# Attention and routed experts on one core: where GpSimd's transfers stand between the mask steps, and how the last stage adds rows

## Chip, cores and metric

One Trainium2 chip, one core. The metric is the device time of one execution of the whole program, in microseconds (us); of the kernel before, three runs were made. The output is compared with a JAX reference in float32.

## What is computed

Four sequences (B = 4) of T = 2048 tokens with 256 features. A causal attention with 16 query heads of width 16 in 4 groups (four query heads share one key and value head), rotary positions, an output projection, the residual and a layer norm. Then a mixture of experts: each token goes to 6 of 32 experts, weighted, and to a shared expert; residual and layer norm again.

```python
scores = jnp.einsum('bhtd,bhsd->bhts', q, k) / scale
scores = jnp.where(causal, scores, -jnp.inf)
attn = jnp.einsum('bhts,bhsd->bhtd', jax.nn.softmax(scores, axis=-1), v)
x = _layernorm(x + attn_out @ Wo + bo)
...
h = _relu2(jnp.einsum('th,eih->tei', x, up_w)) * combine[:, :, None]
moe_out = jnp.einsum('tei,ehi->th', h, down_w)
shared = _relu2(x @ shared_up_w.T) @ shared_down_w.T
x = _layernorm(x + moe_out + shared)
```

## The kernel before, in words

The four sequences, called batch 0 to 3 here, go one after the other through `project` (queries, keys, values), `attend` (attention), `route` (output projection, norm, the experts' scores) and `shared` (shared expert, slots of the tokens). A token's row is then sent, once for each of its 6 experts, to a slot in HBM (`x_slots`); `routed` runs the experts over the slots and stores a row of results per slot (`y_slots`); and for each token its 6 result rows are fetched and added to `acc`, its residual in SBUF. Sending and adding are indirect transfers that GpSimd issues, each with 128 rows and a column of `slot` as its indices, 96 sends (`SENDS` = 16 blocks of tokens x 6) and 96 adds for a batch. An add is a gather from `y_slots` with `compute_op=ALU.add` straight into `acc`.

They are spread over later stages. In `attend`, GpSimd has `splits` (72 small operations on expert weights, batch 0), `sends` of batch b-1 (batches 1, 2, 3) and `adds` of batch b-2 (batches 2, 3), the sends ahead of the adds. `routed` carries further sends and adds, and batch 3's adds stand in a stage of their own, `last`.

**The steps of `attend`.** The work is cut into 16 chunks, each a group g and a quarter J of the queries (512 of them), in the order `CHUNKS` with J = 0, 0, 1, 2, 3, 3, 2, 3, 2, 3, 2, 1, 1, 1, 0, 0; they are called chunk 0 to 15 here. A chunk has 4 (J + 1) steps, one for each 128 keys; there are 160. The last four steps of a chunk lie on the diagonal: of them a part must be masked. For a step k TensorE makes the scores in two pairs of heads (L600), ScalarE takes the exponentials into `pt[k % 4]` (L680), on a diagonal step GpSimd masks 128 columns of it (`affine_select`, L750), and TensorE multiplies with the values (L615) two steps later: `values(k - 2)` stands between the two pairs of scores of step k, and on a diagonal step it waits for the mask. Between them TensorE makes, by a plan written beforehand, the products (L574, L578) whose maxima VectorE takes (L777). 96 of the 160 steps are free of a mask, 64 are not. I call these free steps and mask steps.

GpSimd's program goes through all 160 steps. On a mask step it waits for the exponentials of that step and masks; then, on any step, it issues the share of jobs that belongs to it. The order on GpSimd is thus fixed, and a mask stands behind all the jobs of the steps ahead of it; on free steps GpSimd waits for nothing.

**The last stage** (`last`, L1436 on): SyncE loads `acc` from HBM (L1449), GpSimd waits for it and issues 96 adds (L1460), of which each waits for the one four before it (`s_added[t]`, the same rows of `acc`). The adds go by groups of 24, four blocks of 128 tokens with six each. VectorE waits for a group, then takes its statistics (L1415, L1418), ScalarE a root (L1404), VectorE scales (L1425), SyncE stores (L1431).

Of the kernel before, what the change touches and what calls it, by code (L numbers as in the profile page):

```python
# [7 lines left out]
B, T, D = 4, 2048, 256  # L8
# [5 lines left out]
NGR, EPG, TOPG, TOPK = 8, 4, 4, 6  # L14
EPS = 1e-5
P = 128
# [3 lines left out]
TPC = CH // P  # L20
# [21 lines left out]
SENDS = NT * TOPK  # L42
# [2 lines left out]
PIECES = NX // PIECE  # L45
SPLITS = 6 * PIECES

FIRST, LIMIT, RATE, CARRY = 8, 96, 1.35, 800
VALUES = "values"
ORDER = ((0, 0.35), (VALUES, 0.6), (1, 1.0))  # L50
# [2 lines left out]
def layer(nc, x, xt, wqkv, bqkv, wo, bo, gate, ebias, up, down, rope_cos, rope_sin,  # L53
# [11 lines left out]
    with ctx:  # L65
# [17 lines left out]


        s_sent, *s_added = sems(ctx, "sent", *(f"added{n}" for n in range(TPC)))
        s_ld0, s_ld1, s_st0, s_st1 = sems(ctx, "w_in0", "w_in1", "w_out0", "w_out1")

        qkv_w = sb("qkv_w", [P, C, 2, QKV], f16)
# [94 lines left out]
        for b in range(B):  # L183
# [10 lines left out]
            with w_ctx:  # L194
# [12 lines left out]
                if b == B - 1:  # L207
                    routed(nc, sb, pb, sems, retire, b, w_all, attn, x_row, slot, tile_e[b % 2], x_slots, y_slots,
                           acc, acc_dram, id16, out, s_sent, s_added)
        last(nc, sb, pb, sems, retire, slot, y_slots, acc, acc_dram, out, s_added)  # L210


def w_v(ap, width):
# [207 lines left out]
def attend(nc, sb, pb, sems, retire, b, qs, ks, vs, attn, id32, id16, idb, fut,  # L421
# [79 lines left out]
    with ph:  # L501
# [39 lines left out]
        with ph2:  # L541
# [147 lines left out]
            @block.gpsimd  # L689
            def _(pool):  # L690
                def pieces(n):
                    e0 = n * PIECE
                    nc.gpsimd.dma_start(w_in[n % 2][:, 0, :].rearrange("p (e c i) -> p e c i", e=PIECE, c=C), up[:, e0:e0 + PIECE, :, :]).then_inc(s_ld[n % 2], 16)
                    nc.gpsimd.dma_start(w_in[n % 2][:, 1, :].rearrange("p (e i) -> p e i", e=PIECE), down[:, e0:e0 + PIECE, :]).then_inc(s_ld[n % 2], 16)

                def split(n):
                    piece, at = divmod(n, 6)
                    kind, op = divmod(at, 3)
                    src = w_in[piece % 2][:, kind, :]
                    if kind == 0:  # L700
                        src = src.rearrange("p (e c i) -> p e c i", e=PIECE, c=C)
                        dst = w_out[piece % 2][:, :, 0:4 * FI].rearrange("p e (c s i) -> p e c s i", c=C, s=2)
                        hi, lo = dst[:, :, :, 0, :], dst[:, :, :, 1, :]
                    else:
                        src = src.rearrange("p (e i) -> p e i", e=PIECE)
                        hi, lo = w_out[piece % 2][:, :, 4 * FI:4 * FI + D], w_out[piece % 2][:, :, 4 * FI + D:WROW]
                    if at == 0:
                        pool.wait_ge(s_ld[piece % 2], 32 * (piece // 2 + 1))
                        if piece >= 2:
                            pool.wait_ge(s_st[piece % 2], 16 * (piece // 2))  # L710
                    if op:
                        pool.wait_ge(s_spl, n)
                    if op == 0:
                        nc.gpsimd.tensor_scalar(src, src, W_DN if kind else W_UP, None, ALU.mult).then_inc(s_spl, 1)
                    elif op == 1:
                        nc.gpsimd.tensor_copy(hi, src).then_inc(s_spl, 1)
                    else:
                        nc.gpsimd.tensor_tensor(lo, src, hi, ALU.subtract).then_inc(s_spl, 1)
                    if at == 5:
                        pool.wait_ge(s_spl, n + 1)  # L720
                        nc.gpsimd.dma_start(w_dram[:, piece * PIECE:(piece + 1) * PIECE, :], w_out[piece % 2][:, :, :]).then_inc(s_st[piece % 2], 16)
                        if piece + 2 < PIECES:
                            pieces(piece + 2)

                def send(n):
                    i, k = divmod(n, TOPK)
                    nc.gpsimd.indirect_dma_start(x_slots[(b - 1) % 2], bass.IndirectOffsetOnAxis(slot[(b - 1) % 2][:, i, k:k + 1], 0),  # L727
                                                 xr[:, i, :], None).then_inc(s_sent, 16)

                def add(n):  # L730
                    i, k, t = adding(n)
                    if n == 0:
                        pool.wait_ge(s_acc, 16)
                    if n >= TPC:
                        pool.wait_ge(s_added[t], 16 * ((b - 2) * SENDS // TPC + n // TPC))
                    nc.gpsimd.indirect_dma_start(acc[:, i * D:(i + 1) * D], None, y_slots[b % 2],  # L736
                                                 bass.IndirectOffsetOnAxis(slot[b % 2][:, i, k:k + 1], 0),
                                                 compute_op=ALU.add).then_inc(s_added[t], 16)

                if splits:  # L740
                    nc.gpsimd.memset(empty[:, :], 0.0).then_inc(s_set, 1)
                    pieces(0)
                    pieces(1)
                jobs = splits + sends + adds
                for k, (c, j) in enumerate(steps):
                    if j >= TPC * QCH[c]:
                        r = first_query(k)
                        pool.wait_ge(s_ex, score_at[k, HPG // 2 - 1] + 1)
                        dg = pt[k % NP][:, :, r:r + P]
                        nc.gpsimd.affine_select(out=dg, in_=dg, compare_op=ALU.is_ge, fill=0.0, base=0,  # L750
                                                pattern=[[0, HPG], [1, P]], channel_multiplier=-1).then_inc(s_msk, 1)
                    for n in range(jobs * k // len(steps), jobs * (k + 1) // len(steps)):
                        if n < splits:
                            split(n)
                        elif n < splits + sends:
                            send(n - splits)
                        else:
                            add(n - splits - sends)
                if splits:
                    for n in range(2):  # L760
                        pool.wait_ge(s_st[n], 16 * PIECES // 2)
                if sends:
                    pool.wait_ge(s_sent, 16 * SENDS * b)
                if adds:
                    for t in range(TPC):
                        pool.wait_ge(s_added[t], 16 * (b - 1) * SENDS // TPC)
# [614 lines left out]
class Norm:  # L1381
# [22 lines left out]
            self.nc.scalar.activation(self.sd[:, n * TPC:(n + 1) * TPC], self.mv[:, n * TPC:(n + 1) * TPC, 1],  # L1404
                                      mybir.ActivationFunctionType.Sqrt, bias=self.eps[:, :]).then_inc(self.s_sd, 1)

    def normalise(self, dve, s_added):
        V = self.nc.vector
        for n in range(NC + 1):
            if n < NC:  # L1410
                if s_added is not None:
                    for t in range(TPC):
                        dve.wait_ge(s_added[t], 16 * (self.b * SENDS // TPC + TOPK * (n + 1)))  # L1413
                for i in range(n * TPC, (n + 1) * TPC):
                    V.bn_stats(self.st[:, i, :], self.accv[:, i, :]).then_inc(self.s_st, 1)  # L1415
                for i in range(n * TPC, (n + 1) * TPC):
                    dve.wait_ge(self.s_st, i + 1)
                    V.bn_aggr(self.mv[:, i, :], self.st[:, i, :]).then_inc(self.s_mv, 1)  # L1418
            if n >= 1:
                m = n - 1  # L1420
                dve.wait_ge(self.s_sd, m + 1)
                V.reciprocal(self.rstd[:, m * TPC:(m + 1) * TPC], self.sd[:, m * TPC:(m + 1) * TPC]).then_inc(self.s_rs, 1)  # L1422
                dve.wait_ge(self.s_rs, m + 1)
                for i in range(m * TPC, (m + 1) * TPC):
                    V.tensor_scalar(self.accv[:, i, :], self.accv[:, i, :], self.mv[:, i, 0:1], self.rstd[:, i:i + 1],  # L1425
                                    ALU.subtract, ALU.mult).then_inc(self.s_n, 1)
# [5 lines left out]
        sp.wait_ge(self.s_out, 16 * NC)  # L1432


def last(nc, sb, pb, sems, retire, slot, y_slots, acc, acc_dram, out, s_added):


    b = B - 1
    ph = ExitStack()
    with ph:  # L1440
        s_acc, = sems(ph, "l_acc")
        norm = Norm(nc, sb, sems, ph, "ln", acc, out, b)
        ph2 = ExitStack()
        with ph2:  # L1444
# [7 lines left out]
            @block.gpsimd  # L1452
            def _(pool):
                norm.constants()
                pool.wait_ge(s_acc, 16)
                for n in range(SENDS):
                    i, k, t = adding(n)
                    if n >= TPC:
                        pool.wait_ge(s_added[t], 16 * (b * SENDS // TPC + n // TPC))
                    nc.gpsimd.indirect_dma_start(acc[:, i * D:(i + 1) * D], None, y_slots[b % 2],  # L1460
                                                 bass.IndirectOffsetOnAxis(slot[b % 2][:, i, k:k + 1], 0),
                                                 compute_op=ALU.add).then_inc(s_added[t], 16)

            @block.scalar
            def _(act):
# [1 line left out]

            @block.vector
            def _(dve):
                norm.normalise(dve, s_added)  # L1470
        retire([s_acc] + norm.S)


# [54 lines left out]
```

## Time and profile before

| | before |
|---|---|
| median of 3 runs | 3629.24 us (3626.36 to 3630.48) |
| profiled execution | 3634.83 us, span of its core 3632.6 us |
| TensorE matmul busy | 2669.8 us (73%) |
| VectorE busy | 2562.0 us (71%) |
| GpSimd busy | 1963.0 us (54%) |
| ScalarE busy | 1834.7 us (51%) |
| mean granted TensorE clock | 0.855 |
| last stage (no TensorE work in it) | from 3436.4 us to the end at 3632.6 us |

A row gives the engines by their short names: PE is TensorE's matmuls, PEld its weight loads, DVE VectorE, ACT ScalarE, POOL GpSimd, SPq the transfers that SyncE issues. The busy time of an indirect transfer is the time that GpSimd spends on issuing it, not the time until its rows have landed. L12 is line 12 of the kernel before.

### The profile page before, as it was taken

Reading aid. Unit: us, or ns where it says so; the run is one execution under the profiler, and the core shown is the slowest. Engines: PE = TensorE matmul, PEld = TensorE weight load, DVE = VectorE, ACT = ScalarE, POOL = GpSimd, SP = SyncE. Lnnn points to the kernel's source line nnn. Section 1 sums busy time; section 2 is a strip of 40 time slices with the busy share of each in tenths; the row PEclk is TensorE's granted clock in tenths of the full one; section 3 lists DMA queues with packets and bytes.
Section 4 is the critical chain, followed back from the end, with each engine's and each line's share of the span. In section 5 each row is a group of like instructions: output and inputs, shape, how many; then the busy total and the mean of one; then the engine's idle time right before and its main releaser. Section 6 shows DMA issues by size and latency. Waiting matters only on the chain. (4 is left out here: it accounts for less than half of the span.)

```text
span 3632.6 us, 66525 instructions
## 1 busy us (share of the span) xinstructions
PE 2669.8 (73%) x23052; PEld 1299.4 (36%) x23052; DVE 2562.0 (71%) x5727; ACT 1834.7 (51%) x2933; POOL 1963.0 (54%) x1911
## 2 busy tenths in 40 slices
PE   5999987599997866699987767489898666466300
PEld 3222334322232565322232566322232455355200
DVE  6889845788993587889883578788884559577400
ACT  3467673346776345447665346446666335333200
POOL 5233345522324634435578535434578568599687
PEclk8689898768998999779897899778999899798755
DMA  1323333100001367111244367211144458688655
GB/s 63 118 105 114 131 133 136 52 24 32 37 33 43 131 208 207 53 43 73 62 58 61 128 193 213 88 47 64 58 62 59 140 166 263 222 190 200 167 76 82
DMA packets 251198, 393.62 MB, mean 108 GB/s; under 512 B 20976, under 2 KB 219888, under 8 KB 247792
## 3 DMA queue, kind: packets, MB, share of 16 engines
q1 hardware_dynamic: 173488, 263.50, 22.1%
q0 software_dynamic: 77376, 125.88, 15.5%
q8 instruction: 184, 3.01, 0.4%
q14 instruction: 150, 1.23, 0.1%
HBM read 201.08 MB, written 187.70 MB: 107 GB/s over the span
## 5 line engine op out<-in xcount | busy, mean ns | idle before, releaser
L777 DVE TENSOR_REDUCE mxp<-mx 128x1 f32<-128x512 f32 (+3 forms) x2560 | 1392.6, 604 | 232.5 <-PE mx L574 112.5
L680 ACT ACTIVATE pt<-sc 128x1024 f32<-128x1024 f32 (+3 forms) x1280 | 1096.4, 894 | 642.7 <-PE sc L600 636.9
L574 PE MATMUL mx<-ks,qs 48*128 48x512 f16 (+3 forms) x2560 | 842.3, 393 | 87.7 <-DVE mxp L777 56.6
L615 PE MATMUL pv<-pt,vs 128*32 128x512 f32 (+3 forms) x5120 | 662.1, 592 | 57.7 <-POOL pt L750 56.0
L750 POOL TENSOR_SCALAR_AFFINE_SELECT pt<-pt 128x512 f32<-128x512 f32 x256 | 196.4, 768 | 897.5 <-ACT pt L680 896.2
L600 PE MATMUL sc<-qs,ks 50*128 50x512 f16 (+3 forms) x2560 | 630.4, 375 | 46.7 <-ACT pt L680 29.2
L1350 DVE COPY wt<-w_all 128x1024 f16 x512 | 434.6, 867 | 130.4 <-issue 102.0
L574 PEld LDWEIGHTS mx<-ks,qs 48*128 48x128 f16 x2560 | 210.1, 96 | 810.5 <-DVE mxp L777 721.2
L1272 PE MATMUL o<-wt,hh 128*128 128x256 f16 x1024 | 193.6, 291 | 188.1 <-POOL hl L1332 188.1
L736 POOL DMA_INDIRECT acc<-y_slots,slot x192 | 298.6, 1555 | 48.2 <-issue 48.2
L727 POOL DMA_INDIRECT x_slots<-x_row,slot x288 | 278.4, 967 | 73.7 <-issue 73.7
L1326 POOL TENSOR_TENSOR h<-r 128x512 f32<-128x512 f32 x128 | 159.9, 1249 | 251.1 <-DVE r L1373 250.5
L578 PE MATMUL mx<-fut,idb 64*128 64x128 bf16 (+1 forms) x2048 | 270.1, 225 | 0.0
L1290 ACT ACTIVATE hh<-h 128x512 f16<-128x512 f32 x128 | 80.6, 630 | 370.8 <-POOL h L1326 370.8
L600 PEld LDWEIGHTS sc<-qs,ks 50*128 50x128 f16 x2560 | 176.4, 97 | 186.8 <-ACT pt L680 110.3
L1241 PE MATMUL px<-id,attn 128*128 128x128 f16 x2048 | 150.5, 232 | 105.9 <-DMA attn<-x_slots 52.0
L578 PEld LDWEIGHTS mx<-fut,idb 64*128 64x128 bf16 x2048 | 195.0, 106 | 81.2 <-issue 37.0
L1298 ACT ACTIVATE ys<-o,wc 128x256 f32<-128x256 f32 x512 | 198.7, 471 | 13.1 <-PE o L1272 13.1
L1260 PE MATMUL z<-xt,wt 128*128 128x128 f16 x3072 | 199.9, 223 | 1.1 <-issue 1.1
L1260 PEld LDWEIGHTS z<-xt,wt 128*128 128x128 f16 x3072 | 184.8, 101 | 2.3 <-DVE xt L1366 1.8
L1241 PEld LDWEIGHTS px<-id,attn 128*128 128x128 f16 x2048 | 131.8, 105 | 135.0 <-issue 81.0
L615 PEld LDWEIGHTS pv<-pt,vs 128*32 128x32 f32 x5120 | 105.0, 112 | 203.1 <-POOL pt L750 86.9
(164 smaller groups left out, 3818.9 us busy)
## 6 DMA issues: line engine op xcount, KB each, us to landing
attn<-x_slots SPq DMA_DIRECT2D x128, 576.0 KB, 4.9
y_slots<-ys SPq DMA_DIRECT2D x128, 512.0 KB
x_slots<-empty SPq DMA_DIRECT2D x64, 576.0 KB, 4.9
w_all<-w_dram SPq DMA_DIRECT2D x16, 2304.0 KB, 19.8
w_dram<-w_out POOLq DMA_DIRECT2D x12, 768.0 KB, 4.0
xs<-xt SPq DMA_DIRECT2D x16, 512.0 KB, 4.3
xin<-x SPq DMA_DIRECT2D x16, 512.0 KB, 6.0
acc_dram<-x SPq DMA_DIRECT2D x4, 2048.0 KB, 6.2
```

Source lines behind the costliest of these rows:

```text
L574: mm = nc.tensor.matmul(mx[at % NMX][:, 0:w], qs[lo:lo + M_ROW, q0:q0 + P], ks[lo:lo + M_ROW, kcol(c) + c0:kcol(c) + c0 + w], start=True, ...
L578: mm = nc.tensor.matmul(mx[at % NMX][:, w - P + half * HALF:w], idb[lo:lo + HALF, half, :], fut[lo:lo + HALF, half, half * HALF:P], start= ...
L600: mm = nc.tensor.matmul(sc[at % NSC][:, par, 0:CH - r], ks[lo:lo + M_ROW + 2, kcol(c) + j * P:kcol(c) + (j + 1) * P], qs[lo:lo + M_ROW + 2 ...
L615: mm = nc.tensor.matmul(pv[32 * h:32 * h + 32, r:CH], vs[:, QGR[c], j, :], pt[k % NP][:, h, r:CH], start=(j == 0), stop=(k in ends), tile_ ...
L680: nc.scalar.activation(pt[k % NP][:, 2 * pair:2 * pair + 2, r:CH], sc[at % NSC][:, :, 0:CH - r], ACT.Exp, scale=DH ** -0.5).then_inc(s_ex, 1)
L727: nc.gpsimd.indirect_dma_start(x_slots[(b - 1) % 2], bass.IndirectOffsetOnAxis(slot[(b - 1) % 2][:, i, k:k + 1], 0), xr[:, i, :], None).th ...
L736: nc.gpsimd.indirect_dma_start(acc[:, i * D:(i + 1) * D], None, y_slots[b % 2], bass.IndirectOffsetOnAxis(slot[b % 2][:, i, k:k + 1], 0), ...
L777: nc.vector.reduce_max(mxp[c % 2][:, piece, col:col + 1], mx[at % NMX][:, 0:w], AX.X).then_inc(s_red, 1)
L1241: mm = nc.tensor.transpose(px[q // 2][:, q % 2 * CH + t * P:q % 2 * CH + (t + 1) * P], xh_[:, g % NXG, t, q * P:(q + 1) * P], id16[:, :])
L1260: mm = nc.tensor.matmul(z[g % 2][:, t * P:(t + 1) * P], w[:, c, wh, :], xt_[g % 2][:, xh * C + c, t * P:(t + 1) * P], start=(k == 0), stop ...
L1298: nc.scalar.activation(ys[d % NYS][:, t, :], o[d % 2][t // 2][:, t % 2 * D:(t % 2 + 1) * D], ACT.Copy, scale=wc[:, d * TPC + t:d * TPC + t ...
L1350: nc.vector.tensor_copy(wt[n % NW][:, :], w_all[:, bass.ds(expert[n], 1), :].rearrange("p o c -> p (o c)")).then_inc(s_wt, 1)
```

## The change

In `attend`, jobs are spread by a count of free steps alone: `sum(free[:k])` of 96 takes the place of k of 160. A mask step gets no job. In `last`, the 96 transfers are plain gathers into twelve buffers `yg`; GpSimd no longer waits for `acc`, and from the thirteenth on it waits until VectorE has added the row block that used the buffer before. VectorE adds each buffer to `acc` (`total`), 24 additions ahead of the statistics of a group.

```diff
+NYG = 12
 ...
+                free = [j < TPC * QCH[c] for c, j in steps]
 ...
-                    for n in range(jobs * k // len(steps), jobs * (k + 1) // len(steps)):
+                    for n in range(jobs * sum(free[:k]) // sum(free), jobs * sum(free[:k + 1]) // sum(free)):
 ...
-    def normalise(self, dve, s_added):
+    def normalise(self, dve, s_added, total=None):
 ...
-                if s_added is not None:
+                if total is not None:
+                    for m in range(n * TPC * TOPK, (n + 1) * TPC * TOPK):
+                        total(m)
+                    dve.wait_ge(s_added, (n + 1) * TPC * TOPK)
+                elif s_added is not None:
 ...
+        yg = sb("yg", [P, NYG, D], mybir.dt.float32, ph)
 ...
-                pool.wait_ge(s_acc, 16)
                 for n in range(SENDS):
                     i, k, t = adding(n)
-                    if n >= TPC:
-                        pool.wait_ge(s_added[t], 16 * (b * SENDS // TPC + n // TPC))
-                    nc.gpsimd.indirect_dma_start(acc[:, i * D:(i + 1) * D], None, y_slots[b % 2],
-                                                 bass.IndirectOffsetOnAxis(slot[b % 2][:, i, k:k + 1], 0),
-                                                 compute_op=ALU.add).then_inc(s_added[t], 16)
+                    if n >= NYG:
+                        pool.wait_ge(s_sum, n - NYG + 1)
+                    nc.gpsimd.indirect_dma_start(yg[:, n % NYG, :], None, y_slots[b % 2],
+                                                 bass.IndirectOffsetOnAxis(slot[b % 2][:, i, k:k + 1], 0)).then_inc(s_got[n % NYG], 16)
 ...
+                def total(n):
+                    if n == 0:
+                        dve.wait_ge(s_acc, 16)
+                    dve.wait_ge(s_got[n % NYG], 16 * (n // NYG + 1))
+                    if n >= TPC:
+                        dve.wait_ge(s_sum, n - TPC + 1)
+                    at = adding(n)[0] * D
+                    nc.vector.tensor_tensor(acc[:, at:at + D], acc[:, at:at + D], yg[:, n % NYG, :], ALU.add).then_inc(s_sum, 1)
```

How this moves GpSimd's instructions, in batch 3, before, from chunk 6's last mask on (L750 is a mask, L727 a send, L736 an add; x11 is eleven in a row):

```order
L750 AFFINE_SELECT pt_16<-pt_16 128x4x128
L727 DMA x_slots<-x_row,slot_0 16384x288 x11
L736 DMA acc<-y_slots,slot_0 128x256 x4
L750 AFFINE_SELECT pt_16<-pt_16 128x4x128
L736 DMA acc<-y_slots,slot_0 128x256 x2
L750 AFFINE_SELECT pt_16<-pt_16 128x4x128
L736 DMA acc<-y_slots,slot_0 128x256
L750 AFFINE_SELECT pt_16<-pt_16 128x4x128
L736 DMA acc<-y_slots,slot_0 128x256
L750 AFFINE_SELECT pt_16<-pt_16 128x4x128
L736 DMA acc<-y_slots,slot_0 128x256 x11
```

The same place in the changed kernel, from the four masks of chunk 6 to the end of `attend` (L755 is the mask, L731 the send, L740 the add):

```order
L755 AFFINE_SELECT pt_16<-pt_16 128x4x128 x4
L731 DMA x_slots<-x_row,slot_0 16384x288 x8
L740 DMA acc<-y_slots,slot_0 128x256 x16
L755 AFFINE_SELECT pt_16<-pt_16 128x4x128 x4
L740 DMA acc<-y_slots,slot_0 128x256 x16
L755 AFFINE_SELECT pt_16<-pt_16 128x4x128 x4
L740 DMA acc<-y_slots,slot_0 128x256 x24
L755 AFFINE_SELECT pt_16<-pt_16 128x4x128 x4
L740 DMA acc<-y_slots,slot_0 128x256 x16
L755 AFFINE_SELECT pt_16<-pt_16 128x4x128 x4
L740 DMA acc<-y_slots,slot_0 128x256 x8
```

Before, one or two jobs stand between any two masks of a chunk; now the four masks of a chunk follow each other, and the jobs stand in one run ahead of them: ahead of chunks 7 to 13 these are 8 sends with 16 adds, then 16, 24, 16, 8, 8 and 8 adds. Chunks 14 and 15 have none (L755 x12 ends the stage). Batch 2 has the same order. Batch 1 has sends alone, half as many in each run.

On GpSimd in the last stage, before:

```order
L1398 MEMSET n_eps 128x1
L1460 DMA acc<-y_slots,slot_0 128x256 x96
```

and changed:

```order
L1403 MEMSET n_eps 128x1
L1469 DMA yg<-y_slots,slot_0 128x256 x96
```

The count stays at 96, and the destination is a buffer in place of `acc`.

## Rows read from the trace of the kernel before

**Rows 1.** The page: busy time, and GpSimd's busy tenths in 40 slices.
```profile
PE 2669.8 (73%) x23052; PEld 1299.4 (36%) x23052; DVE 2562.0 (71%) x5727; ACT 1834.7 (51%) x2933; POOL 1963.0 (54%) x1911
...
POOL 5233345522324634435578535434578568599687
```

**Rows 2.** Timeline of GpSimd (start us, us, row), start of the last stage.
```profile
3436.40 0.10 POOL L1398 MEMSET n_eps<- 128x1 f32 x1 [13.53 <-POOLq L118]
3444.36 1.55 POOL L1460 DMA_INDIRECT acc<-y_slots,slot  x1 [7.86 <-DMA acc<-acc_dram]
```

**Rows 3.** L1460 by source line: durations in ns, starts, who waited for whom.
```profile
L1460 POOL DMA_INDIRECT acc<-y_slots,slot x96: 1546/1546/1565, 3444.4 to 3620.2; - x96
...
  DVE n_st L1415: 183.4, 4
```

**Rows 4.** Chain of waits, its end (start us, us, what).
```profile
3620.22 3.83 DMA acc<-y_slots,slot
3624.18 1.41 DVE n_st L1415 x4
```

**Rows 5.** Groups by line: busy us, mean ns | idle before, releaser.
```profile
L736 POOL DMA_INDIRECT acc<-y_slots,slot x192 | 298.6, 1555 | 48.2 <-issue 48.2
L727 POOL DMA_INDIRECT x_slots<-x_row,slot x288 | 278.4, 967 | 73.7 <-issue 73.7
```

**Rows 6.** Stretch 3480 to 3520 us: busy by engine, granted clock, DMA share, GB/s.
```profile
3480.00:3520.00 40.00, 0.00 (x0) 0.00 (x0) 1.68 (x8) 0.30 (x1) 33.58 (x22) 0.50 0.52 72
```

**Rows 7.** VectorE with two SBUF inputs (L410), and adds in routed (L1316), ns min/median/max.
```profile
L410 DVE TENSOR_TENSOR rot<-rc,rs x64: 478/878/2384, 23.1 to 2344.3; 128x320 f32<-128x320 f32 x64
L1316 POOL DMA_INDIRECT acc<-y_slots,slot x96: 1537/1557/1835, 3178.7 to 3421.2; - x96
```

**Rows 8.** L750 by source line, batches 0 to 3, with TensorE's waits in 0 and 1.
```profile
L750 POOL TENSOR_SCALAR_AFFINE_SELECT pt<-pt x64: 624/635/655, 93.0 to 540.9; 128x512 f32<-128x512 f32 x64
...
  PE pv L615: 8.7, 9
L750 POOL TENSOR_SCALAR_AFFINE_SELECT pt<-pt x64: 625/634/652, 732.9 to 1165.3; 128x512 f32<-128x512 f32 x64
...
  PE pv L615: 1.6, 4
L750 POOL TENSOR_SCALAR_AFFINE_SELECT pt<-pt x64: 624/648/1252, 1530.9 to 1990.9; 128x512 f32<-128x512 f32 x64
...
L750 POOL TENSOR_SCALAR_AFFINE_SELECT pt<-pt x64: 625/647/1269, 2368.1 to 2825.6; 128x512 f32<-128x512 f32 x64
```

**Rows 9.** Timeline of GpSimd, batch 1: first mask of chunks 7 to 13.
```profile
988.38 0.63 POOL L750 TENSOR_SCALAR_AFFINE_SELECT pt<-pt 128x512 f32<-128x512 f32 x1 [24.51 <-ACT pt L680]
1017.53 0.63 POOL L750 TENSOR_SCALAR_AFFINE_SELECT pt<-pt 128x512 f32<-128x512 f32 x1 [16.80 <-ACT pt L680]
1058.50 0.63 POOL L750 TENSOR_SCALAR_AFFINE_SELECT pt<-pt 128x512 f32<-128x512 f32 x1 [23.86 <-ACT pt L680]
1090.14 0.63 POOL L750 TENSOR_SCALAR_AFFINE_SELECT pt<-pt 128x512 f32<-128x512 f32 x1 [18.99 <-ACT pt L680]
1109.90 0.63 POOL L750 TENSOR_SCALAR_AFFINE_SELECT pt<-pt 128x512 f32<-128x512 f32 x1 [8.40 <-ACT pt L680]
1129.51 0.63 POOL L750 TENSOR_SCALAR_AFFINE_SELECT pt<-pt 128x512 f32<-128x512 f32 x1 [8.55 <-ACT pt L680]
1143.54 0.63 POOL L750 TENSOR_SCALAR_AFFINE_SELECT pt<-pt 128x512 f32<-128x512 f32 x1 [5.97 <-ACT pt L680]
```

**Rows 10.** Timeline of TensorE's values (L615): batch 1, chunk 7; batch 3, chunk 7.
```profile
989.91 1.06 PE L615 MATMUL pv<-pt,vs 128*32 128x512 f32 x8
...
2630.89 0.85 PE L615 MATMUL pv<-pt,vs 128*32 128x384 f32 x8 [1.82 <-POOL pt L750]
```

**Rows 11.** Stretch just after that wait, columns as in rows 6.
```profile
2630.00:2640.00 10.00, 8.95 (x59) 2.70 (x59) 6.68 (x12) 5.76 (x7) 8.90 (x9) 0.59 0.40 56
```

**Rows 12.** Timeline of SyncE: first transfer after attend, batches 1 to 3.
```profile
1177.33 2.04 SPq L859 DMA_DIRECT2D xin<-x  x4
...
2004.63 1.50 SPq L859 DMA_DIRECT2D xin<-x  x3
...
2839.29 0.94 SPq L859 DMA_DIRECT2D xin<-x  x2
```

More of the change, by code:

```diff
@@ L85, in layer @@
         s_sent, *s_added = sems(ctx, "sent", *(f"added{n}" for n in range(TPC)))
+        s_got = sems(ctx, *(f"got{n}" for n in range(NYG)))
         s_ld0, s_ld1, s_st0, s_st1 = sems(ctx, "w_in0", "w_in1", "w_out0", "w_out1")
@@ L209, in layer @@
                            acc, acc_dram, id16, out, s_sent, s_added)
-        last(nc, sb, pb, sems, retire, slot, y_slots, acc, acc_dram, out, s_added)
+        last(nc, sb, pb, sems, retire, slot, y_slots, acc, acc_dram, out, s_got)
 def w_v(ap, width):
@@ L1432, in store, with last @@
         sp.wait_ge(self.s_out, 16 * NC)
-def last(nc, sb, pb, sems, retire, slot, y_slots, acc, acc_dram, out, s_added):
+def last(nc, sb, pb, sems, retire, slot, y_slots, acc, acc_dram, out, s_got):
     b = B - 1
@@ L1440, in last @@
     with ph:
-        s_acc, = sems(ph, "l_acc")
+        s_acc, s_sum = sems(ph, "l_acc", "l_sum")
+        yg = sb("yg", [P, NYG, D], mybir.dt.float32, ph)
         norm = Norm(nc, sb, sems, ph, "ln", acc, out, b)
@@ L1469, in _ @@
             def _(dve):
-                norm.normalise(dve, s_added)
-        retire([s_acc] + norm.S)
+                def total(n):
[6 more added lines that the diff above has]
+                    nc.vector.tensor_tensor(acc[:, at:at + D], acc[:, at:at + D], yg[:, n % NYG, :], ALU.add).then_inc(s_sum, 1)
+                norm.normalise(dve, s_sum, total)
+        retire([s_acc, s_sum] + norm.S)
 def kernel(**inputs):
```

## Prediction

> **What bounds the kernel.** I read the page first: no engine is busy for more than three quarters of the span, so each stage has to be read by itself, and GpSimd's 40 slices end in 8 and 7 tenths where nothing but the last stage runs [rows 1]. Then the chain of waits from its end. It runs back over GpSimd's 96 adds: the first was issued at 3444.36, 7.86 us late because it waited for `acc` [rows 2], the last at 3620.22, which is (3620.2 - 3444.4) / 95 = 1.85 us from one to the next, 1.55 of issuing and 0.30 between [rows 3]. VectorE waited 183.4 us for them [rows 3]. So the last stage is GpSimd's issuing and nothing else. An add lands 3.83 us after the last issue began [rows 4], and an add waits for the fourth before it, issued 7.4 us earlier, so that wait never shows. The transfer engines are half busy [rows 6].
>
> In `attend` I went by source line to the masks. From the first mask to the last, batch 1 (sends alone) takes 432.4 us, batches 2 and 3 (sends and adds) 460.0 and 457.5, batch 0 (splits) 447.9 [rows 8]. Batches 2 and 3 are 27.6 and 25.1 us longer than batch 1 with the same attention. TensorE's own waits for a mask are 8.7 us in batch 0 and 1.6 in batch 1 [rows 8]. An instance in batch 3 is the second mask of chunk 7, behind two adds: TensorE waits 1.82 us for it [rows 10]. So mask steps are held up by jobs between masks, and that is what the first part removes.
>
> **Last stage, term by term.**
> - Start: GpSimd is ready at 3436.5 [rows 2] and no longer waits for `acc`; first gather at 3436.7. VectorE takes the wait over, in front of its first addition; by 3444.3 seven of the twelve buffers are full and it catches up. GpSimd waits for nothing.
> - Price of a gather. The trace has no plain gather. Nearest rows: a plain indirect send, 967 ns and 73.7 / 288 = 0.26 us before it, at most 0.30, 1.27 together; and an accumulating gather, 1555 ns, 1.85 together [rows 5]. They differ in two things, direction and accumulation. I take 1.27, because the descriptors of 128 rows are the same work either way while accumulating adds work per row; 1.85 stays as the upper bound.
> - The last gather is then issued at 3436.7 + 95 x 1.27 = 3557.4. Landing: 3.83 us for an accumulating one [rows 4], less its 0.58 longer issue, so 3.3. VectorE's addition 0.4 to 0.9 (below), taken at 0.5. Behind it the statistics, root, scaling and store stand as before, from 3624.18 [rows 4] to 3632.6, 8.4 us. End: 3569.6. Gain **63.0 us**.
> - VectorE's 96 additions are new. The nearest row is a two-input operation of 320 columns, 478 ns at its fastest, 878 in the median, where GpSimd computes beside it [rows 7]. At 0.88 they are 84 us, at 0.48 46 us, beside 121 us of issuing: hidden, with 3.4 us for a group's statistics and scaling covered by the twelve buffers, which hold 15 us of gathers. Without that cover the additions would be the bound. The row shows such an operation stretched by a busy GpSimd. The Trainium skill, SBUF — State Buffer, section Who interferes with whom, says that a VectorE instruction with two SBUF inputs and a GpSimd instruction that reads SBUF exclude each other, the later one waiting for the whole of the earlier. By it each gather, if issuing one counts as such a read, could be held for an addition; that is a rival below. The copies of `routed` do not stretch an add's issue, 1557 ns there against 1546 in the last stage where VectorE is nearly idle [rows 3, 7], but they have one SBUF input.
>
> **Attend, term by term.**
> - Batches 0 and 1 lose the waits between masks: 8.7 and 1.6 [rows 8], gain **10.3 us**. A run of jobs ahead of a chunk is covered there: in batch 1 up to 12 sends are 15 us, where 8 sends left 24.51 us of idle time ahead of chunk 7 [rows 9]; of splits up to 9 stand where 5 or 6 stood.
> - Batches 2 and 3. Without jobs between masks they would be as long as batch 1: gain 27.6 + 25.1 = 52.7. But the jobs come back as one run ahead of a chunk's first mask. How much room is there? In batch 1, GpSimd's idle time ahead of the first mask plus the sends that it had issued in the same window (8, 5, 8, 5, 3, 3, 3 for chunks 7 to 13, each 1.27): 24.51 + 10.2 = 34.7, then 23.2, 34.0, 25.3, 12.2, 12.4 and 9.8 us [rows 9]. What now stands there: 8 sends and 16 adds, 10.2 + 16 x 1.86 = 40.0 us; then 29.8, 44.6, 29.8, 14.9, 14.9, 14.9. The first mask is late by 5.3, 6.6, 10.6, 4.5, 2.7, 2.5 and 5.1, **37.3 us** for a batch. Of this TensorE can take little elsewhere: its values for that step begin at 989.91, 0.9 us after the mask of 988.38 with its 0.63 us has ended [rows 9, 10]. 37.3 - 7 x 0.9 = 31.0. Chunks 2 to 6 have sends only, 24 of them being 30.5 us where 34.7 fit. So batch 2 changes by 31.0 - 27.6 = +3.4, batch 3 by 31.0 - 25.1 = +5.9: **+9.3 us**. The change moves the wait; it does not remove it.
> - TensorE's queue behind that wait holds scores and products for maxima too, so ScalarE and VectorE stand still with it.
> - Clock. In the ten microseconds from the 1.82 us wait on, the mean granted clock was 0.59, between the levels of 1.2 and 2.4 GHz [rows 11]. That can cost 0 to 4.1 us. Seven waits of 2 to 10 us will each bring such a fall. Some 6 of the 10 us lie in mask steps, the rest in free steps where GpSimd sets the pace anyway: 0 to 2.5 us each, I take 1.25. 14 x 1.25 = **+17.5**.
> - Against it: while TensorE waits, VectorE empties its three buffers, which may give back up to 1 us each time, 0 to 14 us in all. I take nothing.
> - End of the stage. From the last mask to the next stage's first transfer it is 12.0 us in batch 1, 13.7 in batches 2 and 3 [rows 8, 12], whose last adds stand behind the last mask. Now they stand before chunk 13: gain **3.4**.
> - Attend together: -10.3 + 9.3 + 17.5 - 3.4 = +13.1 us, slower.
>
> **Sum.** -63.0 + 13.1 = -49.9 us. The profiled execution took 3634.83, 5.6 above the median of the runs; the saving is laid on the median: 3629.2 - 49.9 = **3579 us**.
>
> **Rivals.**
> - Cheap stalls. The clock costs nothing and VectorE gives back its 14 us: 3579 - 17.5 - 14 = 3548. For: VectorE is as busy as TensorE in `attend`, so that neither sets the pace alone. Against: it needs VectorE to be behind at each of the seven places, and a clock that has no price although TensorE is the busiest engine [rows 1].
> - Dear stalls. Clock at 2.5 a time and a somewhat dearer gather (1.35): 3579 + 17.5 + 7.6 = 3604.
> - All waits vanish, adds are hidden: 3629.2 - 63.0 - 10.3 - 52.7 - 3.4 = 3500. The rows of idle time speak against it: 29.8 us do not fit where 23.2 are.
> - The gather costs what the accumulating one costs, as it goes the same way from HBM: the last stage then gains only the start. The stage before, from 3436.7 on, less what is not issuing afterwards is 195.9 - 12.2 = 183.7 us; 183.7 - 95 x 1.85 = 7.9, and 3629.2 - 7.9 + 13.1 = 3634, no change that can be told.
> - **Slower:** additions and gathers take turns. Place: the last stage, GpSimd's issue against VectorE's addition. Price: 1.27 + 0.88 = 2.15 us a pair [rows 5, 7], 183.7 - 204.3 = -20.6, so 3629.2 + 20.6 + 13.1 = 3663. It decides from 95 x = 183.7 - 13.1 on, at 1.80 us a gather. The skill's page named above would make this of a gather that counts as a read. Against it: a gather reads only 128 indices, and the adds of `routed` were not held up by busy VectorE [rows 7].
>
> **Chances.** Forecast's mechanisms near their middle (3560 to 3597) 0.60, cheap stalls 0.14, dear ones 0.12, gather at the accumulating price 0.06, taking turns 0.04, all waits gone 0.04. The range 3550 to 3605 holds the first and most of the next two. Within 0.2% (7 us, about what a measurement of this kernel can tell from no change) only the fourth: 0.06; slower 0.04; faster 0.90.
>
> **What would show it.** Last stage: gathers 1.27 us apart, no idle time of GpSimd on VectorE, 130 to 136 us from GpSimd's start to the end. Batches 2 and 3: no idle time of GpSimd ahead of the first masks of chunks 7 to 13, waits of TensorE on them of 2 to 10 us, some 31 us a batch, none between a chunk's masks; first to last mask 470 us or more. Batch 1 some 431, batch 0 near 439. Wrong would be: gathers at 1.5 us or more; batches 2 and 3 shorter than before; additions of 0.9 us with GpSimd waiting.

## The result, and the profile after

The changed kernel takes 3527.4 us (median of 4 runs, 3525.6 to 3528.7) against 3629.9 for the kernel before: a ratio of 0.9715, 95% interval 0.9698 to 0.9732. That is 102 us, where 50 were forecast, and it lies below the range of 3550 to 3605. The direction was right; twice the gain was there. The span of the profiled execution went from 3632.6 to 3526.5 us, 106 less.

The page of the changed kernel, its busy times and the two rows on masks and on TensorE's values (its lines are counted in the changed file: L755 is the mask that was L750, L619 was L615, L740 and L731 are the add and the send):

```profile
span 3526.5 us, 66706 instructions
...
PE 2647.5 (75%) x23052; PEld 1296.5 (37%) x23052; DVE 2596.5 (74%) x5823; ACT 1830.1 (52%) x2933; POOL 1903.4 (54%) x1911
...
L619 PE MATMUL pv<-pt,vs 128*32 128x512 f32 (+3 forms) x5120 | 654.9, 586 | 52.4 <-POOL pt L755 49.3
...
L755 POOL TENSOR_SCALAR_AFFINE_SELECT pt<-pt 128x512 f32<-128x512 f32 x256 | 170.0, 692 | 853.4 <-ACT pt L684 853.2
...
L740 POOL DMA_INDIRECT acc<-y_slots,slot x192 | 296.8, 1546 | 56.6 <-issue 56.6
```

VectorE is busy 34 us longer, with 96 additions of 0.43 us more to do. TensorE still waits 49.3 us for masks, in place of 56.0; the same row before was:

```profile
L615 PE MATMUL pv<-pt,vs 128*32 128x512 f32 (+3 forms) x5120 | 662.1, 592 | 57.7 <-POOL pt L750 56.0 <-ACT ot L668 1.2
```

**Last stage.** GpSimd's gathers by source line, and below them VectorE's additions (ns min/median/max, first and last start, who waited for whom):

```profile
L1469 POOL DMA_INDIRECT yg<-y_slots,slot x96: 942/946/1009, 3396.0 to 3514.9; - x96
its engine sat idle before it (us, times) until:
  issue: 28.3, 92
  DVE acc L1485: 1.2, 4
...
DMA to landing us min/median/max: 2.6/2.7/7.4
L1485 DVE TENSOR_TENSOR acc<-acc,yg x96: 393/426/456, 3404.0 to 3517.6; 128x256 f32<-128x256 f32 x96
its engine sat idle before it (us, times) until:
  DMA yg<-y_slots,slot: 65.9, 82
  DMA acc<-acc_dram: 12.6, 1
```

A gather is issued in 946 ns where the accumulating one took 1546 [rows 3], and one follows the other after (3514.9 - 3396.0) / 95 = 1.25 us. The additions take 0.43 us, and GpSimd waited for them 1.2 us in all. VectorE waits for the gathers now. The stage lasts from 3395.3 to 3526.5, 131 us in place of 196.

**Attend, batches 0 and 3.** By source line, the masks of the changed kernel in batches 0 and 3:

```profile
L755 POOL TENSOR_SCALAR_AFFINE_SELECT pt<-pt x64: 634/634/640, 92.6 to 526.0; 128x512 f32<-128x512 f32 x64
...
  PE pv L619: 0.6, 1
...
L755 POOL TENSOR_SCALAR_AFFINE_SELECT pt<-pt x64: 629/634/1233, 2331.0 to 2793.0; 128x512 f32<-128x512 f32 x64
...
  PE pv L619: 24.3, 7
```

The waits between masks are gone in batch 0, and from first to last mask it is 433.4 us long in place of 447.9 [rows 8]. The 0.6 us left is TensorE's wait for the last mask of the stage, which every batch has. Batch 3 has as much waiting as before, 24.3 us for 23.6. Before it was in 22 pieces:

```profile
L750 POOL TENSOR_SCALAR_AFFINE_SELECT pt<-pt x64: 625/647/1269, 2368.1 to 2825.6; 128x512 f32<-128x512 f32 x64
...
  PE pv L615: 23.6, 22
```

Now it is in seven: the 0.6 us at the last mask, and six waits, 23.7 us together, at the first mask of chunks 7, 8, 9, 10, 12 and 13. In the timeline of TensorE:

```profile
2591.16 1.94 PE L619 MATMUL pv<-pt,vs 128*32 128x512 f32 x8 [4.25 <-POOL pt L755]
...
2627.37 1.49 PE L619 MATMUL pv<-pt,vs 128*32 128x512 f32 x8 [2.76 <-POOL pt L755]
...
2677.77 1.94 PE L619 MATMUL pv<-pt,vs 128*32 128x512 f32 x8 [8.71 <-POOL pt L755]
...
2713.73 1.94 PE L619 MATMUL pv<-pt,vs 128*32 128x512 f32 x8 [2.21 <-POOL pt L755]
...
2754.82 1.07 PE L619 MATMUL pv<-pt,vs 128*32 128x512 f32 x8 [0.81 <-POOL pt L755]
...
2773.65 1.93 PE L619 MATMUL pv<-pt,vs 128*32 128x512 f32 x8 [4.96 <-POOL pt L755]
```

The bracket holds the wait. On GpSimd the cause stands right in front; here the end of the 24 adds ahead of chunk 9, and two masks at once:

```profile
2675.51 1.55 POOL L740 DMA_INDIRECT acc<-y_slots,slot  x1 [0.30 <-issue]
2676.49 1.81 POOL L755 TENSOR_SCALAR_AFFINE_SELECT pt<-pt 128x512 f32<-128x512 f32 x2
```

The mask has no idle time before it, so GpSimd did not wait for the exponentials: it came late itself. At chunk 11 the first mask has no idle time before it either, but no wait of TensorE stands there.

**Where the 106 us went.** Four kinds of stretches, in the spans of both kernels. "Attend" is from the start of its first product for a maximum to the start of its last division; "gap" from there to the next stage's first transfer.

| | before | after | change | forecast |
|---|---|---|---|---|
| attend, batch 0 | 469.4 | 454.9 | -14.5 | -8.7 |
| attend, batch 1 | 453.8 | 450.3 | -3.5 | -1.6 |
| attend, batches 2 and 3 | 482.3 + 480.2 | 480.8 + 483.4 | +1.7 | +26.8 |
| gaps behind attend | 7.3 + 9.2 + 9.9 + 9.5 | 1.6 + 6.5 + 4.1 + 4.2 | -19.6 | -3.4 |
| last stage | 196.2 | 131.2 | -65.0 | -63.0 |
| everything else | | | -5 | 0 |

The gaps are the row that I had hardly looked at. In the trace, the end of batch 0's attend before, on GpSimd, VectorE and SyncE:

```profile
540.91 0.63 POOL L750 TENSOR_SCALAR_AFFINE_SELECT pt<-pt 128x512 f32<-128x512 f32 x1 [0.84 <-ACT pt L680]
541.51 1.64 POOL L718 TENSOR_TENSOR w_out<-w_in,w_out 128x768 f16<-128x768 f32 x1
...
543.45 0.62 POOL L721 DMA_DIRECT2D w_dram<-w_out  x1 [0.30 <-POOL w_out L718]
543.73 0.42 DVE L802 TENSOR_TENSOR attn<-mx,rec 128x256 f32<-128x256 f32 x1
551.03 2.25 SPq L859 DMA_DIRECT2D xin<-x  x4
```

and in the changed kernel:

```profile
528.86 0.42 DVE L807 TENSOR_TENSOR attn<-mx,rec 128x256 f32<-128x256 f32 x1
530.45 3.05 SPq L864 DMA_DIRECT2D xin<-x  x4
```

Before, batch 0's last split and its transfer were issued behind the last mask. GpSimd's program ends `attend` with a wait for the landing of all that it issued, and only then comes to the barrier between the stages. The transfer landed 3.6 us after its start, at 547.1, and the next stage began 4.0 us later still: the landing is a part of the gap, not all of it.

### The profile page after: what moved, and what is told of

Same layout as the page of the kernel before. It is cut to its first block and busy times, and to the rows that moved or that the text cites. A ratio compares the mean times of both kernels' runs of the same rounds, so it can differ in the third digit from the quotient of the medians.

```text
span 3526.5 us, 66706 instructions
## 1 busy us (share of the span) xinstructions
PE 2647.5 (75%) x23052; PEld 1296.5 (37%) x23052; DVE 2596.5 (74%) x5823; ACT 1830.1 (52%) x2933; POOL 1903.4 (54%) x1911
## 3 DMA queue, kind: packets, MB, share of 16 engines
q0 software_dynamic: 68160, 125.88, 14.5%
q14 instruction: 152, 1.25, 0.1%
## 5 line engine op out<-in xcount | busy, mean ns | idle before, releaser
L619 PE MATMUL pv<-pt,vs 128*32 128x512 f32 (+3 forms) x5120 | 654.9, 586 | 52.4 <-POOL pt L755 49.3
L755 POOL TENSOR_SCALAR_AFFINE_SELECT pt<-pt 128x512 f32<-128x512 f32 x256 | 170.0, 692 | 853.4 <-ACT pt L684 853.2
L740 POOL DMA_INDIRECT acc<-y_slots,slot x192 | 296.8, 1546 | 56.6 <-issue 56.6
L731 POOL DMA_INDIRECT x_slots<-x_row,slot x288 | 277.9, 965 | 84.3 <-issue 84.3
L1337 POOL TENSOR_TENSOR hl<-h,hh 128x512 f16<-128x512 f32 x128 | 176.6, 1381 | 0.0
```

What stands on the lines that cost most here:

```text
L619: mm = nc.tensor.matmul(pv[32 * h:32 * h + 32, r:CH], vs[:, QGR[c], j, :], pt[k % NP][:, h, r:CH], start=(j == 0), stop=(k in ends), tile_ ...
```

## The experiments

Each is compared with the kernel before on the same chip. Lengths of stages are from each run's trace.

**One part at a time.** `e1_attend_only` is the kernel before with the first part of the change alone, `e2_last_only` with the second alone.

```diff
-                    for n in range(jobs * k // len(steps), jobs * (k + 1) // len(steps)):
+                    for n in range(jobs * sum(free[:k]) // sum(free), jobs * sum(free[:k + 1]) // sum(free)):
```

> The jobs of attend on free steps, the last stage as before. Theory (the parts are additive, and what I under-counted lies in and around attend): the four attend stages together lose about 16 us, the gaps between attend and the next stage about 20 us, other stages about 4, so 3630 - 40 = 3590 us. The reckoning of the prediction would have 3630 + 13 = 3643 us. If the gaps behind attend shrink only by the 3.4 us of the prediction: 3606 us.

Measured: 3598.0 us, ratio 0.9899 (0.9882 to 0.9916), 36.7 us less than before. The gaps are 1.6, 6.5, 4.1 and 4.1 us; attend is 455.9, 454.8, 480.5 and 481.6.

> The last stage with gathers into twelve buffers, attend as before. Theory: the last stage takes 130.5 us in place of 196, so 3630 - 65.5 = 3564 us, and the gaps behind attend stay at 7.3, 9.2, 9.9 and 9.5 us. If the shorter gaps came from something else than the order of jobs in attend (semaphores, code), they would shrink here too, by about 20 us, to 3545 us.

Measured: 3566.6 us, ratio 0.9818 (0.9794 to 0.9842), 68.1 us less. The gaps stay at 7.3, 9.0, 10.2 and 10.2 us. The two parts make 36.7 + 68.1 = 105 us together, the whole change: within what the runs can tell, they do not touch each other. The first part is worth 37 us, where the forecast had it cost 13. Some 20 of the 37 us are the gaps; batches 2 and 3 together are as long as before (962.1 us for 962.5).

**Are the late masks the adds' doing?** `e3_plain_adds` takes the addition out of the transfers of attend.

```diff
                     nc.gpsimd.indirect_dma_start(acc[:, i * D:(i + 1) * D], None, y_slots[b % 2],
-                                                 bass.IndirectOffsetOnAxis(slot[b % 2][:, i, k:k + 1], 0),
-                                                 compute_op=ALU.add).then_inc(s_added[t], 16)
+                                                 bass.IndirectOffsetOnAxis(slot[b % 2][:, i, k:k + 1], 0)).then_inc(s_added[t], 16)
```

> The changed kernel, but the 96 transfers of attend in batches 2 and 3 are plain gathers into acc, without the addition, each at 1.25 in place of 1.86 us. (acc is overwritten in place of being added to: that part of the result is left out.) Theory (late masks come from a run of adds longer than the window): the longest run is 24 x 1.25 = 30 us in a window of 39, so no TensorE wait on a late mask, and batches 2 and 3 are as long as batch 1 from first to last mask, 429 us in place of 459 and 462: 3527 - 63 = 3464 us. Rival (only the waits of 24 us a batch go, the rest is something else of batches 2 and 3): 3527 - 48 = 3479 us. If the extra length is not the adds' doing: 3527 us.

Measured: 3471.6 us, ratio 0.9558 (0.9540 to 0.9576). From first to last mask batches 2 and 3 take 425.0 and 429.1 us, as long as batch 1 (426.3), with 0.6 us of waits each. By source line, batch 3 of this kernel:

```profile
L754 POOL TENSOR_SCALAR_AFFINE_SELECT pt<-pt x64: 632/637/644, 2299.7 to 2728.8; 128x512 f32<-128x512 f32 x64
...
  PE pv L619: 0.6, 1
```

So what batches 2 and 3 are longer than batch 1 in the changed kernel (30 and 33 us) goes with the adds, and that is more than the 24 us of waits: some 8 us a batch go with them. The edit also takes the accumulation away, so that the length of the runs is at work is shown only together with the next run. The time of the whole lies between the theory and its first rival: from first to last mask the two batches lost 67 us, and 5 came back in their gaps, 6.5 us each in place of 4.1 and 4.2.

**The same jobs, dealt out to fit.** `e4_fitted_windows` keeps every add and send, and gives each window as many as it has time for.

```diff
+ROOM = [0, 0, 25.0, 35.8, 33.6, 34.2, 23.5, 34.2, 23.5, 38.3, 28.1, 12.6, 13.3, 9.2, 0, 0]
...
+                    cost = [1.27] * sends + [1.86] * adds
...
+                        target += sum(cost) * ROOM[c] / sum(ROOM)
+                        while count < jobs and spent + cost[count] <= target + 0.5:
+                            spent, count = spent + cost[count], count + 1
...
+                    for n in range(upto_k[k], upto_k[k + 1]):
```

> The changed kernel with the same jobs, in batches 2 and 3 dealt out by the time that each window between masks has room for (1.27 us a send, 1.86 us an add): ahead of chunks 2 to 13 19, 27, 26 sends, 24 sends and 1 add, then 12, 18, 12, 20, 15, 6, 7, 5 adds. Sum 300 us of jobs in 311 us of windows. Theory: no late mask, batches 2 and 3 about 430 us, 3527 - 60 = 3467 us. Rival (a window filled to 97% is late by chance in several places): 3490 us.

Measured: 3472.8 us, ratio 0.9556 (0.9530 to 0.9582). Its masks in batch 3, by source line:

```profile
L771 POOL TENSOR_SCALAR_AFFINE_SELECT pt<-pt x64: 630/634/636, 2302.4 to 2735.6; 128x512 f32<-128x512 f32 x64
its engine sat idle before it (us, times) until:
  ACT pt L685: 116.9, 64
who waited for it (us, times):
...
  PE pv L620: 0.6, 1
```

All 64 masks wait for their exponentials and none for GpSimd, with the same GpSimd work as in the changed kernel (1905 us busy for 1903). In batch 2, 62 of 64 do, and one late mask costs TensorE 1.2 us. From first to last mask the two batches take 431.7 and 433.2 us, as long as this run's batch 1 (433.0). This version beats both kernels: 162 us below the one before in its own runs.

**Does a late mask belong to its run of jobs, or to its chunk?** `e8_adds_first` lets the adds go ahead of the sends, so that the long runs stand elsewhere.

```diff
-                        elif n < splits + sends:
-                            send(n - splits)
-                        else:
-                            add(n - splits - sends)
+                        elif n < splits + adds:
+                            add(n - splits)
+                        else:
+                            send(n - splits - adds)
```

> The changed kernel with the adds ahead of the sends in attend of batches 2 and 3, the same counts in each run of jobs. Theory (TensorE waits where, and only where, a run of jobs is longer than its window): runs of adds now stand ahead of chunks 2 to 7. 14.9 us in 26 and 29.8 in 36 fit; 44.6 in 34, 44.6 in 34 and 29.8 in 24 don't: three waits on masks in a batch, of some 10, 9.5 and 5.5 us, at chunks 4, 5 and 6, none above 0.5 us at chunks 7 to 13, 25 us a batch as against 24 now. If the length of batches 2 and 3 came from the late chunks themselves, these would still wait there. Gap behind attend: if the kind of the last transfers sets its 4.1 or 6.5 us, batches 2 and 3 now have 6.5 like batch 1; if the amount of jobs sets it, 4.1. Time 3527 + 2 to + 8, 3532 us.

Measured: 3531.6 us, ratio 0.9721 (0.9702 to 0.9740). Batch 3 has 20.9 us of waits: 8.49 at chunk 4, 8.27 at chunk 5, 3.5 at chunk 6, and 0.6 elsewhere; at chunks 7 to 13 it has none. Batch 2 has 17.9 us: 8.66, 5.48 and 2.86 at chunks 4, 5 and 6, 0.24 at chunk 13, and the 0.6. The waits moved with the runs of adds. In TensorE's timeline of batch 3:

```profile
2487.28 1.94 PE L619 MATMUL pv<-pt,vs 128*32 128x512 f32 x8 [8.49 <-POOL pt L755]
...
2538.00 1.94 PE L619 MATMUL pv<-pt,vs 128*32 128x512 f32 x8 [8.27 <-POOL pt L755]
```

Each of the three waits is smaller than reckoned, by 1.2 to 2.0 us in batch 3 and by 1.3 to 4.0 in batch 2. In the changed kernel it is less even: of the seven waits that the prediction reckoned at 4.4, 5.7, 9.7, 3.6, 1.8, 1.6 and 4.2 us, TensorE had 4.25, 2.76, 8.71, 2.21, none, 0.81 and 4.96 in batch 3.

**The gap behind attend.** `e6_one_job_behind` puts one job of each batch, its last, behind the last mask again.

```diff
+                    upto_k = [min(jobs - 1, jobs * sum(free[:x]) // sum(free)) if x < len(steps) else jobs for x in (k, k + 1)]
+                    for n in range(*upto_k if jobs else (0, 0)):
```

> The changed kernel, with the last job of each batch's attend behind its last mask. Theory (the gap behind attend is set by the last transfer, which ends after VectorE): the gaps grow back from 1.5, 6.5, 4.1, 4.2 us to about 7.3, 9.2, 9 and 9 us, all four stages else as long as now: 3527 + 17 to 19 = 3545 us. Rival (the gap came from the whole backlog of jobs between the last masks): one job changes them by less than 1 us each: 3528 us.

Measured: 3542.7 us, ratio 0.9745 (0.9716 to 0.9774), some 15 us above the changed kernel. The gaps are 7.3, 9.2, 8.4 and 8.4 us. One job brings back 16.9 of the 19.6 us: it is the job that stands last, not the backlog. In batches 2 and 3, where 2.7 us are missing, two adds stood behind the last mask before.

**What a gather's issue costs.** `e5_accumulate_to_buffers` has the last stage's gathers accumulate into their buffers.

```diff
+                nc.gpsimd.memset(yg[:, :, :], 0.0).then_inc(s_zero, 1)
...
-                                                 bass.IndirectOffsetOnAxis(slot[b % 2][:, i, k:k + 1], 0)).then_inc(s_got[n % NYG], 16)
+                                                 bass.IndirectOffsetOnAxis(slot[b % 2][:, i, k:k + 1], 0),
+                                                 compute_op=ALU.add).then_inc(s_got[n % NYG], 16)
```

> The changed kernel, with the 96 gathers of the last stage accumulating into their (once zeroed) buffers in place of overwriting them. (From the thirteenth on a buffer holds more than its row block, so the last batch's sums are not the reference's.) It holds the direction HBM to SBUF, the buffers and VectorE's additions fixed and brings back the accumulation alone. Theory (the 0.6 us are the accumulation's): issue 1.55 us, 1.85 from one to the next, last stage longer by 95 x 0.60 = 57 us and some 3 us for zeroing: 3587 us. Rival (the price belonged to acc as destination or to the waits on added): 3527 to 3530 us.

Measured: 3586.8 us in two runs, ratio 0.9867 (0.9836 to 0.9897). The same stage by source line:

```profile
L1471 POOL DMA_INDIRECT yg<-y_slots,slot x96: 1555/1555/2338, 3394.4 to 3573.0; - x96
...
DMA to landing us min/median/max: 3.6/3.8/5.8
```

For a gather of 128 rows the accumulation costs 0.61 us of issue and 1.1 us of landing, and the issue is as dear into a buffer as into `acc` (1555 and 1546 ns). A plain gather and a plain send cost nearly the same issue, 946 and 967 ns. That settles the one price that the trace before had not shown.

**How many buffers.** `e7_two_buffers` sets `NYG = 2`.

> The changed kernel with 2 buffers in place of 12 in the last stage. Theory (twelve buffers hide landing, 2.7 us, and addition, 0.43): with two, a gather waits for the addition of the one two before it, (2.7 + 0.43 + some 0.2) / 2 = 1.65 us each in place of 1.25, last stage longer by 38 us: 3565 us. If GpSimd's issue alone sets the pace at any number of buffers: 3527 us.

Measured: 3585.6 us in two runs (3577.5 and 3593.7), ratio 0.9863 (0.9824 to 0.9903), 58 us above the changed kernel, more than the 38 expected. GpSimd waits for VectorE in 89 of 96 gathers:

```profile
L1469 POOL DMA_INDIRECT yg<-y_slots,slot x96: 943/947/1012, 3407.1 to 3579.8; - x96
its engine sat idle before it (us, times) until:
  DVE acc L1485: 80.8, 89
```

They are (3579.8 - 3407.1) / 95 = 1.82 us apart, not 1.65. In that stage this is 54 us. Where the further 0.17 us of each come from I did not take apart. Twelve buffers do hide landing and additions.

## Why the prediction was wrong, point by point

**Last stage, the start, the gather's price, the cover of the additions:** as forecast. 1.25 us against 1.27; landing 2.7 us against 3.3; additions 0.43 against 0.5; 131.2 us against 133. The gather took the plain send's price, and e5 shows that the difference is the accumulation. One reading was off without effect: at 3444.3, by the prediction's own prices, seven gathers would have been issued, but only four have landed. The rival "gather at the accumulating price" falls with it, and so does the one in which additions and gathers take turns: beside each other a gather is issued in 946 ns and an addition takes 426 ns with a minimum of 393. The Trainium skill, SBUF — State Buffer, section Who interferes with whom, adds to the rule that I had quoted that `tensor_tensor` was not seen to stall a transfer issued by GpSimd; it infers as the reason that the instruction takes only the read side of the shared ports, while making descriptors needs the write side. The trace agrees that nothing stalls: beside 96 such instructions the longest issue is 1009 ns, the shortest 942.

**Attend, batches 2 and 3: mechanism right, terms mis-sized.** The first masks of chunks 7 to 13 are late on GpSimd, and TensorE waits for six of the seven; e3, e4 and e8 show that a run of adds longer than its window is the cause. The forecast from first to last mask was 2 x (432.4 + 31.0 + 8.75) = 944.3 us for both; it was 459.4 + 462.0 = 921.4. Both lie below the 470 us that the prediction named, and batch 2 is shorter than before, by 0.6 us, which it had named as a sign of being wrong. Three terms make up the 23 us.

*The waits at late masks*: 62.0 forecast, 46.8 measured (23.1 and 23.7). A part is the rooms of the windows, read from batch 1 before. Jobs stood between its masks too, and a chunk's last mask that comes later leaves a shorter window behind it. From last mask to first mask the windows of chunks 7 to 13 were 35.1, 23.6, 34.5, 25.8, 12.7, 12.9 and 10.2 us there, and are 35.1, 24.4, 35.4, 26.7, 13.5, 14.2 and 10.1 in batch 1 of e5, at the same granted clock (1.00 in the window of chunk 9 and 0.93 or 0.94 in that of chunk 10). By the latter the masks of batch 3 come 28.2 us late in all, for 31.0 reckoned. The rest may be a TensorE that is slower behind a wait, reaches the next mask later and waits less: I had counted the slower clock beside the wait. e8's expectation did the same, and measured 20.9 and 17.9 where 25 stood.

*The base*: 432.4 a batch forecast, 429.0 measured in batch 1, 6.8 for both. This is chance. With the same instructions batch 1 takes 424.3 us in e5 and 433.5 in e1, and the traces show where: the windows of chunks 9 and 10 are 35.4 and 26.7 us in e5 but 39.2 and 29.0 in the changed kernel, as the granted clock was lower. The window of chunk 9, changed kernel first, e5 below; the middle column after the busy times is the granted clock as a share of 2.4 GHz:

```profile
995.20:1034.40 39.20, 36.95 (x277) 12.08 (x279) 33.06 (x65) 26.52 (x29) 12.17 (x13) 0.87 0.12 46
996.00:1031.40 35.40, 32.88 (x277) 11.17 (x279) 32.80 (x65) 26.51 (x30) 12.17 (x13) 1.00 0.14 51
```

TensorE did the same 277 products in both and waited for no mask in either; in the first it was at 0.50, its lower level of 1.2 GHz, from 1000 to 1010, busy for all of the 10 us. A base that one trace gives is good to some 5 us a batch, and the forecast's base had no such margin.

*The clock and what else follows a wait*: 17.5 forecast, 16.6 measured by the changed kernel's own batch 1 (921.4 - 2 x 429.0 - 46.8). That the two are near is luck: with the batch 1 of e5 it would be 26.0, with that of e1 7.6. What VectorE gives back, a term of the prediction taken at nothing, is in the same remainder, and no run parts the two. The table's 25 us has 2 more, between the last mask and the last division. That the clock falls after a wait is in the windows behind the one of 4.25 us:

```profile
2591.00:2601.00 10.00, 9.84 (x63) 2.96 (x64) 5.47 (x10) 4.42 (x7) 5.05 (x6) 0.52 0.20 28
2601.00:2611.00 10.00, 9.44 (x74) 2.69 (x73) 9.51 (x18) 7.83 (x9) 8.47 (x6) 1.00 0.50 71
```

That all of the remainder is the clock's doing was not shown: no run held the clock fixed.

**End of the stage: the step that failed.** "From the last mask to the next stage's first transfer it is 12.0 us in batch 1, 13.7 in batches 2 and 3 ... gain 3.4." I took batch 1 as free of the cost, but its last send too stood behind its last mask (issued at 1166.1, after the mask at 1165.3), and batch 0's last split and store likewise. The gain was 19.6 us, and e6 shows it: one job behind the last mask costs 5.7, 2.8, 4.2 and 4.2 us. The order of instructions on GpSimd told before any run that such a job was there in every batch. Its price is more than its landing, and why is not shown (last section).

**Batch 0:** forecast -8.7 us, measured -14.5. Its waits for masks were 8.7 us in the kernel before and 8.8 in e2; 0.6 is left, and the stage lost some 6 us more. That more goes than the waits holds over the runs: from first to last mask batch 0 takes 447.9 and 449.6 us in the two traces with jobs between masks, and 424.6 to 435.2 in the eight without. The mean granted clock in the stage rose from 0.88 to 0.90; that the clock is the reason was argued from rows only. **Batch 1:** -3.5 against -1.6; over the eight runs without jobs between its masks this stage takes 424 to 434 us from first to last mask, and in e1 it is 1.0 us longer than before, so the difference says nothing.

**The sum.** Of the 56 us missed in the span, 16 are the gaps, 25 batches 2 and 3, 6 batch 0, 2 each batch 1 and the last stage, and 5 small differences in other stages. All went to the same side. Either of the two large misses alone would have left the time in the range (3563 and 3554 us); together they took it out. For the first part of the change they turn the sign: 13 us of cost were forecast, and e1 shows 37 of gain. No rival was right either: 3527 lies between the cheap stalls (3548) and all waits gone (3500). The gaps and, in a small part, the rooms of the windows have one error in common: the place taken as free of the cost still had some of it.

## What to carry to other kernels

Where a side job stands in front of something that a busy engine waits for, compare the run of jobs with the window in time, not in number: spreading them by count over the right places gave 37 us here, of which 20 came from the stages' ends and none from the two batches with the long runs, and by time another 55 (e4), with no instruction less. When a place is used as the reference "without the cost", check that it is free of it; read it in more than one place or run, as here one and the same stage varied by 9 us; and look at the last instruction of each stage on each engine, since a single job behind the last mask cost 3 to 6 us here. An accumulating gather is paid for on the issuing engine; where another engine is idle, a plain gather with an addition there is cheaper.

## What the runs showed of the hardware

The gap behind attend that remains, when GpSimd has nothing behind the last mask, depends on what it had issued long before: 1.5 to 1.6 us in batch 0 (direct transfers), 6.4 to 6.5 in batch 1 (indirect sends), 4.1 to 4.2 in batches 2 and 3 when accumulating adds were the last, and 6.7 to 6.8 when sends were the last (e8), 6.5 when the adds were made plain (e3). In the changed kernel no transfer runs in the gap, and no engine shows an instruction. The kind of the last transfers goes with it in all seven traces with no job behind the last mask; why, no run here tells. With a job behind the last mask, the next stage's first transfer starts a fixed time after that job's own start, the same in the kernel before and in e6: 7.6 us after a direct store (landed after 3.6), 11.3 after a send and 10.4 after an add (the add in the last stage before landed after 3.8). So 4.0 us behind the store and some 6.6 behind the add are not its landing; these are open too.

The granted clock can fall while TensorE is busy throughout: 0.50 for the ten microseconds from 1000 on in the changed kernel, with 10.00 us busy. The window of 35.4 us in which that happened became 39.2. It comes in one execution and not in another of the same instructions (e5), so two traces of one stage can differ by that much with nothing changed.

An accumulating indirect transfer of 128 rows of 1 KB holds GpSimd for 1.55 us, but a mask right behind it starts 0.98 us after it began (2675.51 and 2676.49 above), about a plain one's issue, and the two overlap in the trace; a mask in that place is shown as 1.24 us long instead of 0.63. Back to back, the mask is done 2.2 us after the transfer's issue began, 0.7 us after that issue ended.
